# VectorE counts the comparisons of three half batches; transposes for y; a new order

### Which function is being tuned?

```python
def _L0_ffn_ref(x, w_gate, w_up, w_down):
    def _sparsify_2to4(h):
        g = h.reshape(B, S, I // 4, 4)
        a = jnp.abs(g)
        _, idx = jax.lax.top_k(a, 2)
        pos = jnp.arange(4)
        mask = (pos == idx[..., 0:1]) | (pos == idx[..., 1:2])
        return (g * mask.astype(g.dtype)).reshape(B, S, I)
    h = silu(einsum('bsh,hi->bsi', x, w_gate)) * einsum('bsh,hi->bsi', x, w_up)
    return einsum('bsi,ih->bsh', _sparsify_2to4(h), w_down)

x = x + tanh(g_xattn[0]) * ssm(ctx_1024, layernorm(x), ...)     # state scan over 256 steps, 16 states
x = x + tanh(g_ffn[0]) * _L0_ffn_ref(layernorm(x), w_gate, w_up, w_down)
```

### What does the change do?

VectorE now counts the comparisons of both halves of batch 3 and of the first half of batch 4, in bf16, in place of the counting matmuls, and masks h from those counts. The eight matmuls of y with the identity become transposes (batches 2 to 4). For the second half of batch 4 ScalarE takes the absolute value of the first two members by itself, as soon as they are there, and VectorE makes their comparison apart. In `PLACED` nearly all slots are new; the diff shows the steps of the last two batches and the slots of the sums.

```diff
@@ constants
+LAST = (B - 1, 1)
 SIGNED = 2
+COUNTED = ((2, 0), (2, 1), (3, 0))
...
@@ PLACED, the steps of the last two batches (all other slots shift too)
-    ("finish", 2, 0): dict(V=45.55), ("finish", 2, 1): dict(V=50.7), ("residual", 2): dict(T=54.45, V=51.6, G=53.3),
-    ("norm", 2): dict(V=54.1, A=54.4), ("normed", 2): dict(T=67.65, A=54.9, V=57.45), ("gate", 2, 0): dict(T=75.57, A=57.45),
-    ("gate", 2, 1): dict(T=76.8, A=58.1), ("gate", 2, 2): dict(T=78.45, A=61.65), ("gate", 2, 3): dict(T=79.27, A=68.85),
-    ("up", 2, 0): dict(T=80.35, V=66.6), ("up", 2, 1): dict(T=82.05, V=74.95), ("up", 2, 2): dict(T=83.77, V=75.5),
-    ("silu", 2): dict(A=76.2), ("up", 2, 3): dict(T=84.42, V=76.7), ("compare", 2, 0): dict(A=95.6, V=76.3),
-    ("finish", 3, 0): dict(V=70.16), ("finish", 3, 1): dict(V=95.7), ("wins", 2, 0, 0): dict(T=89.6, V=78.36),
-    ("wins", 2, 0, 1): dict(T=93.32, V=91.1), ("compare", 2, 1): dict(A=107.75, V=82.55),
-    ("residual", 3): dict(T=107.9, V=114.95, G=102.1), ("down", 2, 1, 0): dict(T=115.3), ("norm", 3): dict(A=110.9, V=115.55),
-    ("normed", 3): dict(T=125.12, A=108.3, V=124.15), ("down", 2, 0, 0): dict(T=111.57),
-    ("wins", 2, 1, 0): dict(T=104.6, V=96.3), ("wins", 2, 1, 1): dict(T=105.65, V=99.7),
-    ("up", 3, 1): dict(T=143.6, V=149.05), ("gate", 3, 0): dict(T=128.65, A=143.5), ("gate", 3, 1): dict(T=142.55, A=147.15),
-    ("compare", 3, 0): dict(A=150.9, V=155.35), ("up", 3, 0): dict(T=133.63, V=137.77), ("down", 2, 0, 1): dict(T=114.95),
-    ("down", 2, 1, 1): dict(T=127.55), ("gate", 3, 2): dict(A=250.5, T=147.89), ("gate", 3, 3): dict(T=168.3, A=267.65),
-    ("wins", 3, 0, 0): dict(V=187.95, T=171.44), ("compare", 3, 1): dict(A=287.6, V=204.5),
-    ("up", 3, 2): dict(T=164.15, V=161.5), ("up", 3, 3): dict(T=173.15, V=189.45), ("wins", 3, 0, 1): dict(T=173.15, V=196.1),
-    ("down", 3, 0, 0): dict(T=174.75), ("wins", 3, 1, 0): dict(V=225.2, T=227.75), ("down", 3, 1, 0): dict(T=191.95),
-    ("wins", 3, 1, 1): dict(T=234.35, V=247.15), ("result", 3, 0): dict(V=253.4, S=205.45), ("down", 3, 0, 1): dict(T=235.65),
-    ("sums", 24): dict(T=56.5), ("sums", 25): dict(T=57.05), ("sums", 26): dict(T=57.67), ("sums", 27): dict(T=83),
-    ("sums", 28): dict(T=87.1), ("sums", 29): dict(T=94.8), ("sums", 30): dict(T=96.92), ("sums", 31): dict(T=97.3),
+    ("finish", 2, 0): dict(V=46.5), ("finish", 2, 1): dict(V=52.65),
+    ("residual", 2): dict(T=75, V=54.05, G=54.4), ("norm", 2): dict(V=55.15, A=54.75),
+    ("normed", 2): dict(T=97.75, A=56.95, V=58.06), ("gate", 2, 0): dict(T=102.32, A=57.5),
+    ("gate", 2, 1): dict(T=104.12, A=58.85), ("gate", 2, 2): dict(T=105.9, A=66.6), ("gate", 2, 3): dict(T=106.57, A=81.15),
+    ("up", 2, 0): dict(T=110.2, V=64.1), ("up", 2, 1): dict(T=110.35, V=72.55), ("up", 2, 2): dict(T=110.97, V=78.5),
+    ("silu", 2): dict(A=92.75), ("up", 2, 3): dict(T=115.05, V=96.75), ("compare", 2, 0): dict(A=121.45, V=76.1),
+    ("finish", 3, 0): dict(V=66.7), ("finish", 3, 1): dict(V=118.55), ("compare", 2, 1): dict(A=136.3, V=123.05),
+    ("residual", 3): dict(T=149.72, V=143.65, G=97.85), ("down", 2, 1, 0): dict(T=161.05),
+    ("norm", 3): dict(A=146.5, V=152.75), ("normed", 3): dict(T=164.3, A=148.25, V=171.07), ("down", 2, 0, 0): dict(T=153.75),
+    ("up", 3, 1): dict(T=193.95, V=206.25), ("gate", 3, 0): dict(T=179.3, A=160.05), ("gate", 3, 1): dict(T=188.85, A=162.25),
+    ("compare", 3, 0): dict(A=182.65, V=207.89), ("up", 3, 0): dict(T=179.05, V=193.45), ("down", 2, 0, 1): dict(T=156.2),
+    ("down", 2, 1, 1): dict(T=173.9), ("gate", 3, 2): dict(A=201.1, T=201.57), ("gate", 3, 3): dict(T=224.3, A=267),
+    ("compare", 3, 1): dict(A=353.95, V=243.8), ("up", 3, 2): dict(T=196.94, V=209.1), ("up", 3, 3): dict(T=212.95, V=232.4),
+    ("down", 3, 0, 0): dict(T=250.5), ("wins", 3, 1, 0): dict(V=336.8, T=289.8), ("down", 3, 1, 0): dict(T=239.55),
+    ("wins", 3, 1, 1): dict(T=302, V=377.45), ("result", 3, 0): dict(V=400.25, S=249.2), ("down", 3, 0, 1): dict(T=315.15),
+    ("sums", 24): dict(T=78.9), ("sums", 25): dict(T=89.05), ("sums", 26): dict(T=106.75), ("sums", 27): dict(T=108.1),
+    ("sums", 28): dict(T=116.77), ("sums", 29): dict(T=118.87), ("sums", 30): dict(T=126.5), ("sums", 31): dict(T=142.43),
+    ("counts", 2, 0): dict(V=103.3), ("counts", 2, 1): dict(V=133.5), ("counts", 3, 0): dict(V=220.9),
+    ("first", 3, 1): dict(A=238.67, V=232.55),
...
@@ -263,6 +264,7 @@
         h_abs = up_raw[:, 1].rearrange("p w (j t) -> p w j t", j=4)
         leads = sb("leads", [P, 6, L])
         folded = leads[:, 0:C]
+        count = [leads[:, 3 * c:3 * c + 2].bitcast(BF16).rearrange("p a (k t) -> p (a k) t", t=L) for c in range(IC)]
         beats = sb("beats", [P, IC, 6, L], BF16)
         h_kept = sb("h_kept", [P, IC, 4, L])
         pick = h_kept[0:2 * NS, 0, 0:2].rearrange("k a (m s p) -> k (a m) s p", m=2, s=2)
@@ -310,8 +312,10 @@
             sem(n) for n in ("s_stats", "s_moments", "s_veps", "s_rstd", "s_shift", "xn_ready"))
         xnt_hi_ready, xnt_lo_ready, gate_out, gate_ready, h_ready, h_abs_ready = (
             sem(n) for n in ("xnt_hi_ready", "xnt_lo_ready", "gate_out", "gate_ready", "h_ready", "h_abs_ready"))
-        leads_ready, beats_ready, kept_ready, result_ready = (
-            sem(n) for n in ("leads_ready", "beats_ready", "kept_ready", "result_ready"))
+        leads_ready, beats_ready, kept_ready, result_ready, pairs_ready, counts_ready = (
+            sem(n) for n in ("leads_ready", "beats_ready", "kept_ready", "result_ready", "pairs_ready", "counts_ready"))
+
+        h_abs_first, beat_first = sem("h_abs_first"), sem("beat_first")
 
         block = stack.enter_context(nc.Block())
 
@@ -669,7 +673,15 @@
                     act.wait_ge(h_ready, 4 * b + 2 * c + 2)
                     if b:
                         act.wait_ge(leads_ready if b <= SIGNED else beats_ready, 3 * (2 * (b - 1) + c + 1))
+                    if (b, c) == LAST:
+                        act.activation(h_abs[:, c, 2:4], h[:, c, 2:4], ACT.Abs).then_inc(h_abs_ready, 1)
+                        continue
                     act.activation(h_abs[:, c], h[:, c], ACT.Abs).then_inc(h_abs_ready, 1)
+                elif kind == "first":
+                    c = step[2]
+                    act.wait_ge(h_ready, 4 * b + 2 * c + 1)
+                    act.wait_ge(beats_ready, 3 * (2 * (b - 1) + c + 1))
+                    act.activation(h_abs[:, c, 0:2], h[:, c, 0:2], ACT.Abs).then_inc(h_abs_first, 1)
                 elif kind == "sign":
                     c = step[2]
                     if b == 0:
@@ -821,10 +833,41 @@
                 elif kind == "compare":
                     c = step[2]
                     dve.wait_ge(h_abs_ready, 2 * b + c + 1)
-                    has(dve, ("wins", b - 1, c, 1))
+                    if (b - 1, c) in COUNTED:
+                        dve.wait_ge(counts_ready, 2 * COUNTED.index((b - 1, c)) + 2)
+                    else:
+                        has(dve, ("wins", b - 1, c, 1))
                     for at, m, d in ((0, 3, 1), (3, 2, 2), (5, 1, 3)):
-                        dve.tensor_tensor(beats[:, c, at:at + m], h_abs[:, c, 0:m], h_abs[:, c, d:d + m],
+                        skip = 1 if (b, c) == LAST and d == 1 else 0
+                        dve.tensor_tensor(beats[:, c, at + skip:at + m], h_abs[:, c, skip:m], h_abs[:, c, d + skip:d + m],
                                           ALU.is_ge).then_inc(beats_ready, 1)
+                elif kind == "first":
+                    c = step[2]
+                    dve.wait_ge(h_abs_first, 1)
+                    dve.wait_ge(counts_ready, 2 * COUNTED.index((b - 1, c)) + 2)
+                    dve.tensor_tensor(beats[:, c, 0], h_abs[:, c, 0], h_abs[:, c, 1], ALU.is_ge).then_inc(beat_first, 1)
+                elif kind == "counts":
+
+                    c = step[2]
+                    n = COUNTED.index((b, c))
+                    part, total = beats[:, c], count[c]
+                    dve.wait_ge(beats_ready, 3 * (2 * b + c + 1))
+                    if b == SIGNED:
+                        dve.wait_ge(beats_ready, 6 * SIGNED)
+                    else:
+                        dve.wait_ge(kept_ready, 8 * (b - 1) + 4 * c + 4)
+                    dve.tensor_tensor(total[:, 0:2], part[:, 0:2], part[:, 3:5], ALU.add).then_inc(pairs_ready, 1)
+                    dve.tensor_tensor(total[:, 2], part[:, 2], part[:, 4], ALU.add).then_inc(pairs_ready, 1)
+                    dve.tensor_tensor(total[:, 3], part[:, 2], part[:, 3], ALU.subtract).then_inc(pairs_ready, 1)
+                    dve.wait_ge(pairs_ready, 3 * n + 2)
+                    dve.tensor_tensor(total[:, 0:4:2], total[:, 0:4:2], part[:, 5:6].broadcast_to([P, 2, L]),
+                                      ALU.add).then_inc(counts_ready, 1)
+                    dve.wait_ge(pairs_ready, 3 * n + 3)
```

(75 more changed lines are left out.)

2 lines of the change are left out of this document (removed).

### What did one profiled run look like?

The page is one execution under the profiler, slowest core; times in us unless marked ns, Lnnn a source line. Parts: engine busy times, 40 slices in busy tenths (PEclk is TensorE's granted clock), DMA queues, the critical chain, the costliest instruction groups (busy, mean ns, idle before and its releaser), DMA issues.

```text
span 204.8 us, 3376 instructions
## 1 busy us (share of the span) xinstructions
PE 174.0 (85%) x1134; PEld 132.5 (65%) x1134; DVE 167.7 (82%) x236; ACT 135.6 (66%) x264; POOL 129.2 (63%) x118
## 2 busy tenths in 40 slices
PE   7997663959885999687599999857999999999994
PEld 7754332635462796554258887544799876899983
DVE  0779885996969999999999999999999788333761
ACT  2869689768948989995496699967369920044200
POOL 5414994999789977999975986999672450100000
PEclk9999999797999589999789999999999999999999
DMA  6829990069949500455930253000001000010001
GB/s 158 242 61 235 319 368 4 1 149 229 201 125 218 118 3 0 102 109 128 219 69 0 48 140 72 0 3 0 0 3 51 3 0 3 0 51 2 3 0 51
DMA packets 9425, 17.86 MB, mean 87 GB/s; under 512 B 1456, under 2 KB 7360, under 8 KB 8640
## 3 DMA queue, kind: packets, MB, share of 16 engines
q1 hardware_dynamic: 9232, 17.61, 34.2%
q10 hardware_dynamic: 176, 0.04, 0.1%
HBM read 13.32 MB, written 1.18 MB: 71 GB/s over the span
## 4 chain that ended last, share of the span: by engine, by line
PE 39%; POOL 15%; issue 10%; DVE 9%; ACT 7%; DVEq 0%; POOLq 0%; ACTq 0%
PE work L1007 16%; PE work L1034 9%; POOL prod L474 7%; POOL leads L490 6%; PE y_ps L879 5%; DVE state L766 4%; PE decay L1034 3%; PE work L1021 3%; DVE drive L699 2%; ACT decay L517 2%; POOL up_lo L439 2%; PE y_ps L873 1%; PE du_ps L1007 1%; ACT up_raw L664 1%; ACT up_raw L654 1%
## 5 line engine op out<-in xcount | busy, mean ns | idle before, releaser
L474 POOL TENSOR_TENSOR prod<-state,bc_all 128x512 f32<-128x512 f32 x64 | 80.5, 1280 | 21.3 <-DVE state L766 10.9
L766 DVE TENSOR_TENSOR_SCAN state<-decay,drive 128x512 f32<-128x512 f32 x64 | 76.3, 1208 | 3.5 <-issue 1.6
L517 ACT ACTIVATE decay<-steps_d,a_neg 128x255 f32<-128x255 f32 x96 | 40.7, 463 | 2.4 <-DVE state L766 2.2
L879 PE MATMUL y_ps<-prod,gather 128*64 128x256 f32 x256 | 37.3, 412 | 4.6 <-POOL prod L474 4.3
L699 DVE TENSOR_TENSOR drive<-du_ps,bc_all 128x1024 f32<-128x1024 f32 (+1 forms) x33 | 38.7, 1173 | 1.8 <-DMA bc_all<-bc_rows_dram 1.0
L879 PEld LDWEIGHTS y_ps<-prod,gather 128*64 128x64 f32 x256 | 18.0, 145 | 18.4 <-POOL prod L474 8.5
L1007 PE MATMUL work<-xnt_hi,up_lo 128*128 128x256 f32 x120 | 26.3, 302 | 1.4 <-DVE h L820 0.7
L1007 PE MATMUL work<-xnt_hi,up_hi 128*128 128x256 f32 x120 | 24.8, 289 | 0.0
L1007 PE MATMUL work<-xnt_lo,up_hi 128*128 128x256 f32 x120 | 24.8, 289 | 0.0
L1007 PEld LDWEIGHTS work<-xnt_hi,up_lo 128*128 128x128 f32 x120 | 19.5, 200 | 5.8 <-issue 2.9
L1034 PE MATMUL work<-down_sb,h_kept 128*128 128x256 f32 x96 | 21.9, 381 | 0.0
(11 more groups left out here) (134 smaller groups left out, 263.5 us busy)
## 6 DMA issues: line engine op xcount, KB each, us to landing
bc_all<-bc_rows_dram SPq DMA_DIRECT2D x12, 512.0 KB, 7.4
steps_d<-steps_sb SPq DMA_DIRECT2D x24, 128.0 KB, 2.4
bc_all<-bc_rows_dram SPq DMA_DIRECT2D x6, 256.0 KB, 5.8
x_sb<-in_x_dram SPq DMA_DIRECT2D x4, 256.0 KB, 5.7
up_raw<-in_w_gate_dram SPq DMA_DIRECT2D x1, 1024.0 KB, 7.6
up_raw<-in_w_up_dram SPq DMA_DIRECT2D x1, 1024.0 KB, 9.7
...
```

The costliest lines, as they stand in the source:

```text
L474: pool.tensor_tensor(prod[:, n % N_PROD], state[:, n % N_STATE], bc_all[:, b % 2, 1, step[2] % NH][:, None].broadcast_to([P, 2, L]), ALU.m ...
L517: last = act.activation(decay[n % N_DECAY][:, r, 1:L], steps[:, 1:L], ACT.Exp, scale=a_neg[:, 2 * c + r, np:np + 1])
L766: dve.tensor_tensor_scan(state[:, n % N_STATE].rearrange("p a t -> p (a t)"), decay[n % N_DECAY][:].rearrange("p a t -> p (a t)"), drive[: ...
L879: last = pe.matmul(y_ps[HALF * r:HALF * r + HALF, c], gather[:], prod[:, n % N_PROD, r], start=False, stop=(np == NH - 1), tile_position=( ...
```

### What were the times without the change?

| | before |
|---|---|
| median of 3 runs | 206.41 us (206.12 to 211.79) |
| profiled execution, its own time | 206.56 us |
| its span in the profile | 204.8 us |
| TensorE matmul busy | 174.0 us (85%) |
| VectorE busy | 167.7 us (82%) |
| ScalarE busy | 135.6 us (66%) |
| GpSimd busy | 129.2 us (63%) |
| the 64 scans on VectorE | 76.3 us, 1208 ns each |
| comparisons on VectorE (batches 3 and 4) | 8.2 us, 12 instructions |
| masking products of batches 3 and 4 on VectorE | 5.9 us, 16 instructions |

### Faster or slower?

| | before | after |
|---|---|---|
| median | 206.94 us | 210.93 us |
| span of the profiled execution | 204.8 us | 208.7 us |
| scan 0 starts | 15.84 us | 15.93 us |
| ScalarE begins the four silu of batch 3 | 159.54 us | 161.56 us |
| scan 63 starts | 159.53 us | 163.02 us |

The account below looks back on a forecast made before the run. VectorE was taken to bound the kernel until the last scan at 160.7 us, TensorE's chain from 175 us on. Sum: 206.4 - 0.1 (transposes) - 1.3 + 0.9 - 0.8 + 0.4 = 205.6 us, range 202.9 to 208.1.

Parts of the forecast that it names:

- The counting of batch 3 comes out at about 0.: Before the last residual on VectorE: counts add 3.4 us, some 2 fill pauses, down matmuls cover 1.5 more; about 0.
- my 1.7: On VectorE: five bf16 sums, 2,048 elements per half, estimated at 1.7 us, with 2.8 us as the bound.
- the 2.7 us of matmuls taken from batch 3: On TensorE: twelve counting matmuls removed per half batch, about 1.33 us of issue per set, 4.0 us for three halves.
- The new order gives nothing but an error of 1 us.: Until the last scan at 160.7 us: VectorE nearly always busy, scans and products unchanged, so nothing but 1 us either way.
- The last batch gains 0.8 us (-1.3 + 0.9 - 0.8 + 0.4).: Batch 4, from its gate and up matmuls to the down matmuls: net effect of removed counting matmuls and VectorE's new work.
- the four terms: Gate and up sooner, -1.3; last h held back, +0.9; early comparison and split absolute value, -0.8; gain partly unused, +0.4.
- The way to the other side,: Slower case: bf16 sums at fp32 rate, residual 3 2.5 us later, last h 1 us later: 209 us; slower: 0.08.

### Why was the prediction wrong?

The forecast was 205.6 us with a range of 202.9 to 208.1; 210.93 were measured. The main cause is that VectorE counts batch 3. With all the new code in the order of before the kernel took 211.01 us, 1.019 times the kernel before, and with the counting of batch 3 alone given back to TensorE 207.07, a ratio of 0.9992. The second cause is the new order: in it, with batch 3 counted by matmuls, the kernel still took 209.79 us, a ratio of 1.012 (1.0001 to 1.024). The two don't add up: one costs about 4 us alone and the other about 2.5, and both together cost 4.4. In the changed kernel, giving the counting back brought only 1.1 us by the medians and 1.9 by the ratios, with overlapping intervals, and how the loss divides there was not measured more closely.

**The counting of batch 3 comes out at about 0.** This step failed. I added 3.4 us to VectorE, took 2 us of it as filling its pauses and 1.5 as covered by the down matmuls. The sums themselves were sized well where nothing stood beside them: five of them ran from 176.40 to 177.82 us, 1.4 us against my 1.7. An instruction of 512 elements took 0.42 us and one of 256 took 0.28, where fp32 ones take 0.68 and 0.41. By the slope that is half the time for an element. The Trainium skill, page "VectorE: DVE Perf Modes", section "Mode 2×_1P — pack two bf16 into one 32-bit read", has two bf16 values read at once and two results a cycle; the trace agrees. But the first half's sums ran from 169.88 to 172.81, 2.9 us, as GpSimd did its last products beside them: the second sum, of 256 elements, took 1.36 us and ended 0.15 us after GpSimd did. And there was less to be filled than 2 us. Behind the last h of batch 3 VectorE had waited for TensorE 0.55 us for a count and 0.62 us for the turned y, 1.2 us together; now the sums, the maskings, the comparisons of the second half and the gating of y stand in one row. From the start of that last h to the last residual VectorE took 7.46 us before, and 10.03 with everything changed in the order of before.

**What no term of the sum had: the clock.** The prediction lists the 2.7 us of matmuls taken from batch 3 as work that TensorE saves, and has no term for the pause they leave. They had stood just where TensorE would otherwise wait for the gating of y. Without them it was idle 3.85 us in the order of before and 2.05 us in the new one. The granted clock fell to half (0.5, the level of 1.2 GHz, against 1.0 or 2.4 GHz), 1.3 us before the end of the longer pause and 0.8 us behind the shorter one: 0.80 and then 0.73 in the means of the stretches from 170 to 184 us in the order of before, 0.86 from 176 to 186 us of the changed kernel, where the kernel before had 1.00. The 24 down matmuls took 7.65 and 7.16 us instead of 5.34. In the order of before this is the largest part, shown by a run: with 28 idle matmuls in the pause the clock stayed at 1.00 and the kernel took 208.57 instead of 211.01 us. The Trainium skill, page "TensorE: Matmul & The Clock Gate", section "HAM oscillation — how this bites in real kernels", describes pauses between bursts of matmuls that bring the clock to half for the burst behind them; the traces agree. In the changed kernel 16 idle matmuls brought 209.72 us, 1.2 less. But in its profile the clock stayed at 1.00 and the stretch from the silu of batch 3 to the turning of batch 4's normed tile took 21.17 us against 21.16, because TensorE then waited longer for VectorE, 1.29 us for maskings in the middle of the down matmuls. So no profile shows the fallen clock on the path of the changed kernel, and the source of the 1.2 us stays open.

**The new order gives nothing but an error of 1 us.** This failed too. In every profile of a kernel with the new order the silu of batch 3 begin later, by the means of the distances from the first scan by 2.1 us, and the kernel in the new order with batch 3 counted by matmuls took 1.012 times the kernel before. I had looked at VectorE's busy share alone, which is indeed about the same (28.86 and 29.21 us of the stretch from 110 to 140). The lateness is older than batch 3: by the same means the silu of batch 1 begin 66.5 us behind the first scan instead of 65.1 and those of batch 2 111.5 instead of 109.2, and from there to the silu of batch 3 both orders need about 35 us. The scans around it are not late, the 49th starts 110 to 111 us behind the first in both orders. But the gates of batch 2 have later slots on TensorE in the new order, and its silu stand at 46.95 instead of 45.5. No run put these slots back, so what makes batch 2 late is read and not shown.

One place in batch 3 catches the eye and isn't the source. The new order puts the counting of batch 2's first half ahead of batch 3's turning of y on TensorE. In the changed kernel, whose y was ready at 137.47:

```profile
138.23 0.82 PE L1067 MATMUL work<-beats,plus_b 128*128 128x256 bf16 x3 [5.42 <-ACT beats L692]
...
140.77 0.87 PE L1023 MATMUL work<-ident,mixed 128*128 128x128 f32 x4
...
142.11 0.75 DVE L799 TENSOR_TENSOR x_sb<-work,x_sb 128x256 f32<-128x256 f32 x2
```

and in the kernel before, whose y was ready at 133.34:

```profile
133.39 1.16 PE L979 MATMUL work<-ident,mixed 128*128 128x128 f32 x8 [1.21 <-DVE mixed L780]
```

TensorE waited 5.42 us for the comparisons of batch 2 and then ran at half the clock, as the stretch behind it shows for the changed kernel:

```profile
132.00:138.00 6.00, 0.82 (x8) 0.29 (x4) 6.00 (x8) 5.31 (x9) 5.75 (x5) 0.99 0.00 0
138.00:141.50 3.50, 3.27 (x16) 2.44 (x16) 3.44 (x4) 3.05 (x8) 3.18 (x3) 0.53 0.00 0
```

So y was turned 3.3 us after it was ready. But the norm behind it needs GpSimd, and there its reciprocal root came late for another reason:

```profile
146.92 0.71 POOL L487 TENSOR_TENSOR rstd<-veps,power 128x2 f32<-128x2 f32 x1
```

Its input was done at 144.53 us, 2.4 us earlier, and GpSimd went to it straight from four products begun at 142.00. Batch 3's first gate matmul came at 153.63 instead of 151.50 us, 2.1 us late, where the silu of batch 2 had been 2.7 us late (127.23 against 124.52). This was read from the trace; no run put the one step back.

**The last scans.** They start 3.5 us late, at 163.02 instead of 159.53, and look like the cause. With the sums that GpSimd waited for moved forward in the changed kernel the last scan started at 160.70, and the kernel took 211.9 us, a ratio of 1.0214 against 1.0213. The h of batch 3 waits for its gates' silu as well, and these began at 162.09 us instead of 161.56.

**The last batch gains 0.8 us (-1.3 + 0.9 - 0.8 + 0.4).** The mechanism was right and the gain smaller, 0.3 us. From the transposes of the normed tile to VectorE's last instruction it took 23.32 us against 23.62, and 23.25 to 23.38 us in all nine profiles with this part of the change; which of the four terms was mis-sized was not measured. The maskings of the first half did hold the last h back, 0.6 us after its gate was ready, and the first comparison did come early, at 198.46. With this part and the transposes alone the kernel took 207.07 us, a ratio of 0.9992 (0.9967 to 1.0017).

**The way to the other side,** bf16 sums at the fp32 rate for 209 us, named the right place and the wrong mechanism: alone, the sums took 1.4 us and not the 2.8 of that rate.
